# GpSimd's row gathers in an equivariant graph convolution: the wait ahead of a buffer slot is moved from one event of the pipeline to a later one

### Which function is being tuned?

```python
h = jnp.maximum(_layernorm(x), 0.0)
weight = silu(silu(rbf(edge_weight) @ fc_w1 / 8**.5) @ fc_w2 / 64**.5) @ fc_w3 / 64**.5
w00, w01, w10, w11 = jnp.split(weight, 4, axis=1)      # 32 columns each, per edge
l1_s, l1_v = fctp(h, lin1_ws, lin1_wv)                 # a linear layer per node
gs, gv = l1_s[src], l1_v[src]                          # gathered per edge
o00 = w00 * gs * sh0
o01 = w01[:, :, None] * gs[:, :, None] * sh1[:, None, :]
o10 = w10[:, :, None] * gv * sh0[:, :, None]
o11 = w11 * (einsum('ecm,em->ec', gv, sh1) / 3**.5)
agg = segment_sum(concat(o00, o11, o01, o10), dst) / count
out = x + sc(h) + tanh(agg_s @ alpha_w * a / 8) * lin2(agg)
```

### What was edited?

One wait of GpSimd is on another semaphore. `w_s_ready` is raised by VectorE when a group's `w_s` has been computed, `near_ready` by TensorE after the last near product of the group, which reads the group's finished messages. Both are counted in groups, so the number waited for is the same.

```diff
                             if not first:
                                 if u == 0:
                                     pool.wait_ge(src_in[s.phase], src_loads(s))
-                                pool.wait_ge(w_s_ready, s.i * SLOTS + u - SLOTS + 1)
+                                pool.wait_ge(near_ready, s.i * SLOTS + u - SLOTS + 1)
                                 pool.nop(nofuse=True)
```

### What does the profiler show before the change?

The page is one execution under the profiler, slowest core; times in us unless marked ns, Lnnn a source line. Parts: engine busy times, 40 slices in busy tenths (PEclk is TensorE's granted clock), DMA queues, the critical chain, the costliest instruction groups (busy, mean ns, idle before and its releaser), DMA issues. The chain is left out here.

```text
span 3120.2 us, 39014 instructions
## 1 busy us (share of the span) xinstructions
PE 1981.3 (64%) x9991; PEld 1335.5 (43%) x9991; DVE 1673.1 (54%) x4467; ACT 1093.3 (35%) x3268; POOL 1516.8 (49%) x1628
## 2 busy tenths in 40 slices
PE   5666666675565665666676756666565776655656
PEld 5344444444343444444444434444343444443434
DVE  7445545554554454555555545555455555555556
ACT  6333333343333333323333323333233333343334
POOL 6544445444544544454454544544445554444443
PEclk8678777777777777777777777777777777786888
DMA  7211212221211112111111111211111111122211
GB/s 204 49 45 39 44 36 48 46 44 38 48 36 42 41 43 45 35 43 35 40 38 40 40 36 37 42 37 36 39 38 38 39 41 40 37 62 55 49 42 43
DMA packets 321833, 142.44 MB, mean 46 GB/s; under 512 B 237155, under 2 KB 296220, under 8 KB 321756
## 3 DMA queue, kind: packets, MB, share of 16 engines
q0 software_dynamic: 50016, 102.51, 12.9%
q1 hardware_dynamic: 259494, 33.18, 7.1%
q10 hardware_dynamic: 12246, 6.06, 0.7%
HBM read 127.87 MB, written 13.75 MB: 45 GB/s over the span
## 5 line engine op out<-in xcount | busy, mean ns | idle before, releaser
L946 POOL DMA_INDIRECT lin_g<-lin_table,src_ix x1563 | 1475.8, 944 | 1551.6 <-DVE w_s L1373 1070.4
L1020 PE MATMUL ps_sums<-near_sums,far_hot 128*128 128x1 f32 x520 | 118.6, 297 | 957.4 <-DVE agg L1432 858.4
L996 PE MATMUL ps_w<-w,h 128*128 128x256 f32 x1566 | 576.6, 523 | 120.6 <-ACT h L1113 104.7
L1432 DVE SCALAR_TENSOR_TENSOR agg<-ps_sums,at_lo,agg 128x130 f32 x260 | 91.5, 352 | 1011.9 <-remote 861.6
L1020 PEld LDWEIGHTS ps_sums<-near_sums,far_hot 128*128 128x128 f32 x520 | 101.2, 243 | 1119.7 <-issue 1018.0
L1132 ACT ACTIVATE near_sums<-ps_near 128x257 f32<-128x257 f32 x261 | 100.7, 386 | 1235.1 <-remote 952.6
L996 PEld LDWEIGHTS ps_w<-w,h 128*128 128x128 f32 x1566 | 419.4, 296 | 185.6 <-ACT h L1113 114.2
L1124 ACT ACTIVATE lin_sh<-lin_g,harm 128x128 f32<-128x128 f32 x1563 | 482.2, 392 | 0.0
L1008 PE MATMUL ps_near<-msg,onehot 128*64 128x257 f32 x3126 | 465.0, 439 | 0.0
L1370 DVE TENSOR_TENSOR msg<-lin_sh,ps_w 128x576 f32<-128x576 f32 (+1 forms) x261 | 196.1, 751 | 386.5 <-PE ps_w L996 182.6
L1008 PEld LDWEIGHTS ps_near<-msg,onehot 128*64 128x64 f32 x3126 | 231.3, 158 | 223.3 <-issue 163.3
(11 more groups left out here) (175 smaller groups left out, 1980.6 us busy)
## 6 DMA issues: line engine op xcount, KB each, us to landing
lin_g<-lin_table,src_ix POOLq DMA_INDIRECT x1563
dist_in<-in_edge_weight SPq DMA_DIRECT2D x67, 96.0 KB
lin_table<-lin_out SPq DMA_DIRECT2D x24, 256.0 KB, 3.2
x_in<-in_x SPq DMA_DIRECT2D x24, 256.0 KB
xq<-in_x SPq DMA_DIRECT2D x23, 256.0 KB, 4.0
harm<-in_edge_attr SPq DMA_DIRECT2D x66, 48.0 KB
out_dram<-x_in ACTq DMA_DIRECT2D x11, 256.0 KB
out_dram<-rows_in ACTq DMA_DIRECT2D x11, 256.0 KB
```

What stands on the lines that cost most here:

```text
L946: pool.indirect_dma_start(slot_tiles(s, u)[rows, t, :], None, lin_table, bass.IndirectOffsetOnAxis(ap=src_ix[rows, s.phase, u, col:col + 1 ...
L996: mm = pe.matmul(ps_w[:, 2 * j * P:(2 * j + 2) * P], cols[:, j, :], w3[:], start=True, stop=True)
L1020: pe.matmul(ps_l2(i)[:, COUNT:COLS], far_hot[:, u, :], near_sums[:, u % 2, MSG:], start=True, stop=True)
```

### How long did it take before?

| | |
|---|---|
| time, median of 3 runs | 3117.23 us (3111.17 to 3141.08) |
| profiled execution, its time and its span | 3122.05 us, 3120.2 us |
| TensorE matmul busy | 1981.3 us (64%) |
| VectorE busy | 1673.1 us (54%) |
| GpSimd busy | 1516.8 us (49%) |
| ScalarE busy | 1093.3 us (35%) |
| mean granted TensorE clock | 0.767 of full speed |
| first and last start of a group's addition to `agg` (line 1432) | 118.4 us, 3110.4 us |

### What was predicted before the run?

No engine was busy a whole group's 11.55 us; late TensorE events during GpSimd's gathers were taken as the limit. After the change, 259 x 9.7 + 128 us of start and end = 2640 us, 2430 to 3150 in 8 of 10 cases.

### What happened to the run time?

New time over old: 0.8621, so faster.

The changed kernel took 2732.69 us (median of ten runs, 2669.87 to 2774.97) against 3120.05 us before (ten runs, 3094.53 to 3146.90). The ratio is 0.8621, 95% interval 0.8562 to 0.868; it compares fast runs alone, those near each kernel's fastest, and so differs from the quotient of the two medians, 0.876. The profiled execution took 2713.27 us, its span is 2711.4 us.

What follows compares the result with a forecast made beforehand.

Steps and rivals of the forecast that it cites:

- Reading the lateness as the work of the gathers: TensorE's events get through late while GpSimd issues gathers; near sums taken up 1.2 or 1.5 us after the last gather.
- The term per group: Each group's time after the change: 7.5 us issue, 1.3 us event, 0.6 us GpSimd start, 9.4 us; 9.7 us taken.
- a second set could hardly follow at once: On GpSimd: near products come some 6 to 7 us after w_s, so GpSimd goes quiet after each set.
- The 0.3 us allowed for VectorE's extra work: Extra VectorE work of every fourth group, taking the time per group from 9.4 to 9.7 us.
- the 128 us that were assumed: Time for the kernel's start and end, 128 us, added to 259 groups of 9.7 us.
- Waiting for TensorE's own event as the means: GpSimd waits for such an event itself, goes quiet after each set, the event arrives, then the next set starts.
- No wait for rows: Gathered rows still have nearly two groups' time to land, so no wait for them was expected.
- The other side: Sets delay TensorE's events from their start; 7.5 us issue and 6 us work alternate, 3620 us; slower by over 1%: 0.20.

### Why was the prediction right?

**The cause.** The kernel became faster because most of GpSimd's sets of gathers, six gathers for each group of edges, stopped following each other at once. From about the fourth gather of a set on, the events by which TensorE tells ScalarE and VectorE that a matmul is done arrive late; behind a single set most come about 1.5 us after its last gather, and a second set at once keeps them waiting into it or past its end, up to 12 us. In the traces the sets that begin within 1 us of the end of the one before fell from 99 to 34 of 255, and the intervals between groups of over 12 us from 104 to 34 of 260. What these take beyond the short intervals fell by 547 us, the short ones grew by 140 us in all, and the difference is the 409 us between the two profiled spans to within 2 us. With the old wait kept and one added for the landing of the set before, so that no two sets meet, the kernel took 2570.97 us against 3058.63 on the same chip; with the new wait, but sets issued in pairs, 3236.40 us, although its sets began latest of all (25.15 us on average behind the product that frees their slot; 12.63 us in the changed kernel, 1.01 us before). So the spacing is the cause, and neither the event that brings it about nor the later start. TensorE's clock has little part in it: TensorE's busy time fell by 18 us only.

**Reading the lateness as the work of the gathers: right.** It rested on two places in the timeline where ScalarE took up a group's near sums some 1.2 to 1.5 us behind the last gather of a run of gathers, 10.35 us and 2.74 us after the products had ended. With the gathers left out after the first four groups VectorE's idle time ahead of its additions was 37.9 us in place of 1011.9, and the kernel took 1834.12 us; with rows of a quarter of the bytes it took 3083.62 us, so it is not the amount moved. The Trainium skill, "Perfetto Trace Analysis", section "Tensor Engine Instruction (MATMUL, LD_WEIGHTS)", says that the end of a matmul in a profile is estimated from its size, and that its event is pushed only when PSUM has acknowledged the writes. The trace agrees that the end of the row is not the event: ScalarE's copy began up to 12.04 us behind that end in the kernel before. Whether the write or the event was late it doesn't show.

**The term per group: right in kind, slightly small.** The sum took 7.5 us of issue, 1.3 us until the event is through and 0.6 us until GpSimd starts, 9.4 us, and 9.7 us with the extra work of every fourth group. Measured: 9.95 us on average, 9.33 us in the median. The usual group is what the sum says: a set took 7.20 us and GpSimd's rest up to the next one 2.17 us in the median, against 1.3 + 0.6 + 0.3 = 2.2 us. The step that fell short was that a second set could hardly follow at once. Where the event that GpSimd now waits for got through before a set had ended it still could, and 34 intervals of 14.94 us on average lift the mean by (14.94 - 9.20) x 34 / 260 = 0.75 us above the 9.20 us of the others. The 0.3 us allowed for VectorE's extra work in every fourth group do not show beside that: outside the long intervals the four groups of an iteration take 9.15 to 9.27 us each. So the total came as near as it did partly by luck, with one term too many and one left out. The span outside the 260 intervals was 2711.4 - 260 x 9.95 = 124 us, against the 128 us that were assumed, so the difference between 2640 us and the profiled span lies in the groups. Of the 34 second sets 25 belong to the same one of the four groups of an iteration; why the event gets through there, no run tests.

**Waiting for TensorE's own event as the means: sufficient, not necessary.** The prediction put the gain down to GpSimd falling quiet until the blocked event is through. It does so, but with the old wait and one for the landing of the set before, neither of them on TensorE, no set of 255 followed at once, and a group took 9.40 us.

**No wait for rows: right.** In the trace of the changed kernel VectorE sits idle for 1.8 us in all, and ScalarE not at all, ahead of the operation that first reads gathered rows. In the kernel that lets only one set be in flight there are such waits, 283.0 us on VectorE and 111.8 us on ScalarE, and it is the fastest of those that gather for every group.

**The other side, gathers and group work strictly in turn at 13.5 us a group, did not come.** It supposed that a set holds up TensorE's events from its start. Events do get through in the first part of a set: in the kernel before, all 345 recorded events of matmuls that ended within 3 us of the start of a set, or of the first of two, arrived within 0.03 us. So it was after the change: with a set begun at 1470.90 us, the matmuls that place the sums ended at 1472.76 and ScalarE's copy of their result started at 1472.80.

### What carries over to other kernels?

When an engine waits long after its producer's row has ended, and the waits end just behind another engine's run of instructions, suspect that run, even if the two share no data. A wait that releases work as early as its data allow can be too early: look at what the released work collides with, and space it with any event that comes regularly. Judge such a wait by the distribution of its intervals, since here the short intervals grew from 8.66 to 9.20 us and the kernel still took 12 to 14% less time.

### What did the runs show of the hardware?

- A set of six gathers of 128 rows on GpSimd holds up TensorE's events: behind products that ended while a set ran alone, ScalarE's copy began 1.71 us late on average in the kernel before (83 groups), behind those in the first of two sets back to back 7.12 us (97 groups), with GpSimd idle 0.24 us (74 groups).
- The first part of a set does not hold them up. In the kernel before, all 345 recorded events of matmuls that ended within 3 us of the start of a set, or of the first of two, arrived within 0.03 us; all 476 of matmuls that ended 5 to 10 us after it, beside one set or two back to back, were late, by 0.9 us or more. Beside a single set more than half of these 121 came between 1.4 and 1.6 us after its last gather; beside two sets 284 of 355 came only after the last gather of the second.
- Held-up events come out in a row. In the record of semaphores of the changed kernel four events of TensorE, of matmuls that ended at 1465.55, 1466.15, 1466.98 and 1467.78 us, arrived at 1470.16, 1470.22, 1470.28 and 1470.34 us. VectorE's events were not held up: those of its additions came within 11 ns of their ends in 9 of 10 cases.
- The issue of a gather takes GpSimd 0.94 to 0.95 us with rows of 512 and of 128 bytes alike. The Trainium skill, "Perfetto Trace Analysis", section "DMA Instruction — SWDGE (GPSIMD)", says that such a row ends when the descriptors have been generated, not when the data have moved; the trace agrees, for a set that had to wait for the landing of the one before began 2.26 us after that one's last gather ended.
- TensorE's mean granted clock was 0.767 of full speed before, where it was busy 64% of the span, 0.813 after at 72%, and 0.96 without gathers at 92%.
